# Opening of a four-layer gated cross-attention network: attention weights fetched ahead of x, x's norm taken pair by pair and turned between layer 0's weight products

## What was changed

The queue of SyncE issues layer 0's attention weights before x. The opening no longer normalises x by itself: it takes `layer_norm`, the helper that the other stages use, with statistics of a pair in two buffers, the root by a power on GpSimd, and one bank (6) for the turned pair. VectorE measures pair c-1 and normalises pair c-2 behind the blocks of chunk c; TensorE turns pair c-3 at the start of chunk c, and ScalarE stores it there; what is left of the pairs follows behind the last chunk, and scores wait for all of it. The context's transposes use banks 6 and 7, and the context's normalised transpose comes behind the keys and values of chunk 0. The product of bias and gate goes behind the norm on VectorE, so that GpSimd adds it after x has been normalised. `layer_norm` itself, of which the functions stand above (lines 135 to 220), is not changed.

```diff
@@ -233,12 +233,10 @@
     ident_zero, ident_made = sem("ident_zero"), sem("ident_made")
     ctx_normalised, ctx_turned, ctx_stored = sem("ctx_normalised"), sem("ctx_turned"), sem("ctx_stored")
     gates_made = sem("gates_made")
-    x_normalised, x_turned, x_stored = sem("x_normalised"), sem("x_turned"), sem("x_stored")
     c_in, c_norm = sb("c_in", [P, KD]), sb("c_norm", [P, KD])
     c_stats, c_mv, c_small = sb("c_stats", [P, 6]), sb("c_mv", [P, 2]), sb("c_small", [P, 3])
     c_gb, g_in = sb("c_gb", [P, 2]), sb("g_in", [P, 8])
-    stats, mv = sb("stats", [P, TILES, 6]), sb("mv", [P, TILES, 2])
-    h, t, rs = sb("h", [P, TILES]), sb("t", [P, TILES]), sb("rs", [P, TILES])
+    x_measure, x_root, x_normalise, x_turn, x_store, x_stored = layer_norm(core, ctx, sem, "open_norm")
 
     def sync(sp):
         for j in range(PAIRS):
@@ -254,14 +252,13 @@
         act.wait_ge(small_in, 80)
         nc.scalar.activation(core["gate_attn"][:, :], g_in[:, 0:4], ACT.Tanh)
         nc.scalar.activation(core["gate_ffn"][:, :], g_in[:, 4:8], ACT.Tanh).then_inc(gates_made, 1)
+        act.wait_ge(ctx_turned, 1)
+        nc.scalar.activation(core["ctx_t"][:, :], ps[:, 6, 0:P], ACT.Copy).then_inc(ctx_stored, 1)
+
+    def scalar_context(act):
         act.wait_ge(ctx_turned, 2)
-        nc.scalar.activation(core["ctx_t"][:, :], ps[:, 0, 0:P], ACT.Copy)
-        nc.scalar.activation(core["ctx_norm_t"][:, :], ps[:, 1, 0:P], ACT.Identity,
+        nc.scalar.activation(core["ctx_norm_t"][:, :], ps[:, 7, 0:P], ACT.Identity,
                              bias=c_gb[:, 1:2], scale=c_gb[:, 0:1]).then_inc(ctx_stored, 1)
-        for j in range(PAIRS):
-            act.wait_ge(x_turned, j + 1)
-            nc.scalar.activation(core["xt"][:, :, PAIR * j:PAIR * (j + 1)],
-                                 ps[:, 6 + j % 2, :].rearrange("p (c n) -> p c n", c=DC), ACT.Copy).then_inc(x_stored, 1)
 
     def gpsimd(pool):
         nc.gpsimd.memset(core["ident"][:, :], 0.0).then_inc(ident_zero, 1)
@@ -278,39 +275,33 @@
         vector_root(nc, dve, c_mv[:, 1:2], c_small[:, 0:1], c_small[:, 1:2], c_small[:, 2:3])
         nc.vector.tensor_scalar(c_norm[:, :], c_in[:, :], c_mv[:, 0:1], c_small[:, 2:3],
                                 ALU.subtract, ALU.mult).then_inc(ctx_normalised, 1)
-        for i in range(TILES):
-            if i % 2 == 0:
-                dve.wait_ge(x_in[i // 2], 16)
-            nc.vector.bn_stats(stats[:, i, :], core["x"][:, i, :])
-        dve.drain()
-        for i in range(TILES):
-            nc.vector.bn_aggr(mv[:, i, :], stats[:, i, :])
-        dve.drain()
-        vector_root(nc, dve, mv[:, :, 1], h[:, :], t[:, :], rs[:, :])
-        for i in range(TILES):
-            nc.vector.tensor_scalar(core["xn"][:, i, :], core["x"][:, i, :], mv[:, i, 0:1], rs[:, i:i + 1],
-                                    ALU.subtract, ALU.mult).then_inc(x_normalised, 1)
-        dve.wait_ge(gates_made, 1)
+
+    def measure(dve, j):
+        dve.wait_ge(x_in[j], 16)
+        x_measure(dve, j, tiles_of(core["x"]))
+
+    def normalise(dve, j):
+        x_normalise(dve, j, tiles_of(core["x"]), tiles_of(core["xn"]))
 
     def tensor(pe):
         pe.wait_ge(ident_made, 1)
         pe.wait_ge(small_in, 80)
-        nc.tensor.transpose(ps[:, 0, 0:P], c_in[:, :], core["ident"][:, :]).then_inc(ctx_turned, 1)
+        nc.tensor.transpose(ps[:, 6, 0:P], c_in[:, :], core["ident"][:, :]).then_inc(ctx_turned, 1)
+
+    def tensor_context(pe):
         pe.wait_ge(ctx_normalised, 1)
-        nc.tensor.transpose(ps[:, 1, 0:P], c_norm[:, :], core["ident"][:, :]).then_inc(ctx_turned, 1)
-        for j in range(PAIRS):
-            pe.wait_ge(x_normalised, 2 * j + 2)
-            if j >= 2:
-                pe.wait_ge(x_stored, j - 1)
-            for c in range(DC):
-                for u in range(2):
-                    last = nc.tensor.transpose(ps[:, 6 + j % 2, c * PAIR + u * P:c * PAIR + (u + 1) * P],
-                                               core["xn"][:, 2 * j + u, c * P:(c + 1) * P], core["ident"][:, :])
-            last.then_inc(x_turned, 1)
-        pe.wait_ge(x_stored, PAIRS)
-        pe.wait_ge(ctx_stored, 1)
-
-    return {"sync": sync, "scalar": scalar, "gpsimd": gpsimd, "vector": vector, "tensor": tensor}
+        nc.tensor.transpose(ps[:, 7, 0:P], c_norm[:, :], core["ident"][:, :]).then_inc(ctx_turned, 1)
+
+    def turn(pe, j):
+        pe.wait_ge(ctx_stored, 2)
+        x_turn(pe, j, tiles_of(core["xn"]), bank=6)
+
+    def store(act, j):
+        x_store(act, j, [(core["xt"], None, None)], bank=6)
+
+    return {"sync": sync, "scalar": scalar, "scalar_context": scalar_context, "gpsimd": gpsimd, "vector": vector,
+            "measure": measure, "root": x_root, "normalise": normalise, "tensor": tensor, "tensor_context": tensor_context,
+            "turn": turn, "store": store, "stored": x_stored, "ctx_stored": ctx_stored, "gates_made": gates_made}
 
 
 def stage_attention(core, a, name, width, scale, plan, following, source, out_tile, gate, bias,
@@ -392,8 +383,8 @@
             @block.sync
             def _(sp):
                 if opens:
+                    fetch(sp, plan)
                     before["sync"](sp)
-                    fetch(sp, plan)
                 fetch(sp, following)
 
             @block.gpsimd
@@ -418,6 +409,9 @@
                                             base=KEYS - 1, pattern=[[0, 1]], channel_multiplier=-1).then_inc(mask_made, 1)
                     nc.gpsimd.affine_select(out=half[:, 1:2], in_=half[:, 1:2], compare_op=ALU.is_ge, fill=0.0,
                                             base=-KEYS, pattern=[[0, 1]], channel_multiplier=1).then_inc(mask_made, 1)
+                if opens:
+                    for j in range(PAIRS):
+                        before["root"](pool, j)
                 if bias:
                     pool.wait_ge(bias_made, 1)
                 for j in range(PAIRS):
@@ -442,6 +436,8 @@
                         last = nc.tensor.transpose(ps[:, n % 2, q * P:(q + 1) * P], src, core["ident"][:, :])
                     last.then_inc(w_turned, 1)
                 pe.wait_ge(w_stored, len(turns))
+                if opens:
+                    pe.wait_ge(before["ctx_stored"], 1)
 
                 def keys_values(c):
                     if c >= 2:
@@ -452,16 +448,24 @@
                     last.then_inc(kv_ready, 1)
 
                 keys_values(0)
+                if opens:
+                    before["tensor_context"](pe)
                 for n, (c, lhs, rhs, cols, _) in enumerate(folds):
                     if n % per_chunk == 0:
                         if c + 1 < chunks:
                             keys_values(c + 1)
+                        if opens and c >= 3:
+                            before["turn"](pe, c - 3)
                         pe.wait_ge(blocks_made, c + 1)
                     if n >= 4:
                         pe.wait_ge(fold_stored, n - 3)
                     nc.tensor.matmul(ps[:, 2 + n % 4, 0:cols], lhs, rhs, start=True,
                                      stop=True).then_inc(fold_ready, 1)
                 pe.wait_ge(fold_stored, len(folds))
+                if opens:
+                    for j in range(chunks - 3, PAIRS):
+                        before["turn"](pe, j)
+                    pe.wait_ge(before["stored"], PAIRS)
                 if narrow:
                     pe.wait_ge(ctx_twice_made, 1)
                     for b in range(B):
@@ -543,11 +547,18 @@
                                          ACT.Copy).then_inc(kv_stored, 1)
 
                 store_kv(0)
+                if opens:
+                    before["scalar_context"](act)
                 for n, (c, _, _, cols, dst) in enumerate(folds):
                     if n % per_chunk == 0 and c + 1 < chunks:
                         store_kv(c + 1)
+                    if opens and n % per_chunk == 0 and c >= 3:
+                        before["store"](act, c - 3)
                     act.wait_ge(fold_ready, n + 1)
                     nc.scalar.activation(dst, ps[:, 2 + n % 4, 0:cols], ACT.Copy).then_inc(fold_stored, 1)
+                if opens:
+                    for j in range(chunks - 3, PAIRS):
+                        before["store"](act, j)
 
                 for i in range(TILES + TURN):
                     if i < TILES:
@@ -576,7 +587,7 @@
                 dve.wait_ge(weights_in, weights_total)
                 if bias and gate is None:
                     nc.vector.tensor_copy(bias_row[:, 0:1], bias_row[:, 0:1]).then_inc(bias_made, 1)
-                elif bias:
+                elif bias and not opens:
                     nc.vector.tensor_scalar(bias_row[:, :], bias_row[:, :], gate, None, ALU.mult).then_inc(bias_made, 1)
                 if narrow:
                     nc.vector.tensor_copy(ctx_twice[:, :, :, :], context[:, :].rearrange("p (b k) -> p b k", b=B)
@@ -593,6 +604,17 @@
                                 kv[:, c, kind, b, :].unsqueeze(1).to_broadcast([P, per, KEYS]),
```

(11 more changed lines are left out.)

## What the kernel has to compute

```python
def _layernorm(x, axis=-1, eps=1e-05):
    m = jnp.mean(x, axis=axis, keepdims=True)
    v = jnp.var(x, axis=axis, keepdims=True)
    return (x - m) / jnp.sqrt(v + eps)

def _L0_xattn_ref(q, kv, Wq, Wk, Wv, Wo, bo):
    NUM_HEADS = 16
    HEAD_DIM = 64
    ...
    qh = (q @ Wq).reshape(B, N, NUM_HEADS, HEAD_DIM).transpose(0, 2, 1, 3)
    kh = (kv @ Wk).reshape(B, M, NUM_HEADS, HEAD_DIM).transpose(0, 2, 1, 3)
    vh = (kv @ Wv).reshape(B, M, NUM_HEADS, HEAD_DIM).transpose(0, 2, 1, 3)
    scores = jnp.einsum('bhnd,bhmd->bhnm', qh, kh) * scale
    attn = jax.nn.softmax(scores, axis=-1)
    out = jnp.einsum('bhnm,bhmd->bhnd', attn, vh)
    out = out.transpose(0, 2, 1, 3).reshape(B, N, INNER)
    return out @ Wo + bo

x = x + jnp.tanh(g_xattn[0]) * _L0_xattn_ref(_layernorm(x, axis=-1), ctx_512, L0_xattn_Wq, ...)
x = x + jnp.tanh(g_ffn[0]) * _L0_ffn_ref(_layernorm(x, axis=-1), ...)
...
```

## The kernel as it stood

| | |
|---|---|
| time, median of 3 runs | 2205.1 us (2204.99 to 2206.41) |
| span of the profiled execution | 2207.7 us |
| TensorE busy | 1956.6 us (89% of the span) |
| VectorE busy | 1183.6 us (54%) |
| ScalarE busy | 920.2 us (42%) |
| GpSimd busy | 536.6 us (24%) |

### Its profile

The page is one execution under the profiler, slowest core; times in us unless marked ns, Lnnn a source line. Parts: engine busy times, 40 slices in busy tenths (PEclk is TensorE's granted clock), DMA queues, the critical chain, the costliest instruction groups (busy, mean ns, idle before and its releaser), DMA issues. The chain is left out here.

```text
span 2207.7 us, 34060 instructions
## 1 busy us (share of the span) xinstructions
PE 1956.6 (89%) x12515; PEld 1501.4 (68%) x12579; DVE 1183.6 (54%) x2356; ACT 920.2 (42%) x1881; POOL 536.6 (24%) x957
## 2 busy tenths in 40 slices
PE   5995996787688889999999899799899899999997
PEld 4663885576546656666666588656688688888897
DVE  4773223438726368888888634467534543223232
ACT  4221002323355568888888623233332332222232
POOL 0012322330024322222222333301223132221222
PEclk9997996589899999999999999899999899999999
DMA  3004552000033864433332130210000444655684
GB/s 99 1 1 138 167 151 53 28 18 2 1 34 92 230 168 96 96 80 82 82 83 71 38 95 1 32 41 1 15 1 1 159 142 146 196 175 159 186 283 162
DMA packets 169668, 198.94 MB, mean 90 GB/s; under 512 B 43627, under 2 KB 139906, under 8 KB 163360
## 3 DMA queue, kind: packets, MB, share of 16 engines
q1 hardware_dynamic: 157840, 183.67, 28.5%
q0 software_dynamic: 10944, 13.03, 3.2%
q10 hardware_dynamic: 720, 0.07, 0.0%
HBM read 162.45 MB, written 36.70 MB: 90 GB/s over the span
## 5 line engine op out<-in xcount | busy, mean ns | idle before, releaser
L3045 DVE TENSOR_REDUCE l3s_mx<-banks 128x1 f32<-128x1024 f32 x256 | 308.4, 1215 | 26.8 <-PE banks L2941 26.2
L1295 PE MATMUL banks<-l3f_xrt,l3f_w 128*128 128x256 f32 (+1 forms) x1536 | 275.5, 340 | 1.5 <-issue 1.5
L1295 PEld LDWEIGHTS banks<-l3f_xrt,l3f_w 128*128 128x128 f32 x1536 | 248.1, 191 | 26.9 <-issue 1.7
L2941 PE MATMUL banks<-l_stack 128*128 128x512 bf16 x960 | 250.1, 382 | 10.3 <-PEq L44 7.5
L1580 DVE TENSOR_SCALAR l3f_sg<-banks 128x256 f32<-128x256 f32 (+1 forms) x192 | 71.9, 374 | 280.1 <-PE banks L1295 280.1
L1362 ACT ACTIVATE l3f_sg<-l3f_sg 128x256 f32<-128x256 f32 (+1 forms) x192 | 72.3, 376 | 201.8 <-DVE l3f_sg L1580 201.8
L3036 ACT ACTIVATE x_features<-banks,l3s_mx 128x1024 f32<-128x1024 f32 x128 | 142.5, 1113 | 25.4 <-DVE l3s_mx L3045 24.4
L2941 PEld LDWEIGHTS banks<-l_stack 128*128 128x128 bf16 x1024 | 100.7, 98 | 75.8 <-issue 11.5
L3036 ACT ACTIVATE xn_tokens<-banks,l3s_mx 128x1024 f32<-128x1024 f32 x128 | 142.5, 1113 | 19.2 <-DVE l3s_mx L3045 19.1
L1308 PE MATMUL banks<-l3f_w,l3f_ht 128*128 128x256 f32 x624 | 138.5, 379 | 0.0
L2957 PE MATMUL banks<-ident,xn_tokens 128*128 128x128 f32 x832 | 120.5, 277 | 17.9 <-DVE l_shared L3008 9.9
(11 more groups left out here) (551 smaller groups left out, 3551.2 us busy)
## 6 DMA issues: line engine op xcount, KB each, us to landing
l3f_w<-in_L_ffn_gate_up_w_dram SPq DMA_DIRECT2D x24, 2048.0 KB, 8.3
l3f_w<-in_L_ffn_down_w_dram SPq DMA_DIRECT2D x24, 1024.0 KB, 7.5
l0f_w<-in_L_ffn_W_dram SPq DMA_DIRECT2D x16, 1024.0 KB, 7.4
l_stack<-l_q_part SPq DMA_DIRECT2D x64, 256.0 KB, 6.2
l_stack<-l_k_part SPq DMA_DIRECT2D x64, 256.0 KB, 12.4
l_q_part<-l_stack SPq DMA_DIRECT2D x24, 256.0 KB, 3.0
l_k_part<-l_stack SPq DMA_DIRECT2D x24, 256.0 KB, 3.7
l_values<-l_shared SPq DMA_DIRECT2D x16, 256.0 KB, 3.8
```

Source lines behind the costliest of these rows:

```text
L1295: last = nc.tensor.matmul(ps[:, f % 4, h * PAIR:h * PAIR + size(t)], w1_sb[:, p, dc, h * FF + f * P:h * FF + (f + 1) * P], xrt[:, p, dc, 0 ...
L2941: last = nc.tensor.matmul(ps[:, 2 * (v % SCORES) + h, :], stack[p][0][s][:, r, si * P:(si + 1) * P], stack[p][1][s][:, r, h * 512:(h + 1) ...
L3045: nc.vector.tensor_reduce(mx[:, v % RING:v % RING + 1], ps[:, 2 * (v % SCORES):2 * (v % SCORES) + 2, :].rearrange("p a n -> p (a n)"), AX_ ...
```

## A guess before measuring

One core runs stage after stage, with no overlap across phases in the first 52.6 us. Scores at 16 + 19.7 + 2 + 3 - 1 + 4 = 43.7 us, some 9 us earlier, shift the rest: 2196 us, range 2191.5 to 2200.5.

## Measured

Run time stayed within half a per cent, down by 0.41%.

The kernel after takes 2197.31 us (median of 4 runs, 2196.12 to 2198.6), the kernel before, run beside it, 2205.66 us (2204.99 to 2206.41): 8.35 us less, a ratio of 0.9959 with a 95% interval of 0.9946 to 0.9971, which stands for a gain of 6.4 to 11.9 us. The span of the profiled execution is 2196.9 us, against 2207.7.

What follows compares the result with a forecast made beforehand.

Steps and rivals of the forecast that it cites:

- Weights complete at 12.8 us: Opening loads: with weights first in the queue, layer 0's 3.28 MB are in at 12.8 us, 11 with a steeper start.
- Turns of Wq take 3.2 us: Layer 0's opening on TensorE: the turns take 3.2 us, so products begin near 16 us in place of 32.9.
- Products, with x between them, 19.7 + 2 + 3 - 1 = 23.7 us: Opening: products alone 19.7 us, VectorE work not fitting 2, TensorE's five pairs of x 3, less 1 of overlap.
- The 2 us of VectorE's work that might not fit: Opening: of VectorE's statistics and normalising (5.3 + 5.3 us, plus aggregates), some 2 us may not fit its waits.
- The lockstep: Opening's eight chunks: period grows from 2.2 to some 4.7 us, 20 us in all, giving 2212 us; slower had chance 0.03.
- A tail of three pairs of x, turned behind the last fold, 4 us: Behind the last fold: three pairs alternate turn and store through one bank, about 1.3 us each, 4 us.
- Scores near 43.7 us, 9 us earlier: End of the opening: layer 0's first scores start near 43.7 us in place of 52.59, some 9 us earlier.
- The rest of the program shifts as a block: Everything behind the first scores moves by the same some 9 us, since its loads hang on its own stages.

Runs made afterwards that it cites:

- the repeat: Both kernels, before and after, run once more with no edit on the same chip: after 2197.64 us (9 runs), before 2205.83 us (18 runs).

## Looking back

### Why the prediction was right in its total and wrong in its terms

The prediction was 2196 us, in a range of 2191.5 to 2200.5; 2197.31 was measured. The forecast gain of 9 us came out as 8.35, but not for the reasons given.

**The main cause.** Layer 0's attention weights no longer wait for x, neither in the DMA queue nor in TensorE's list, so the turns of Wq begin at 13.85 us in place of 29.75, and layer 0's attention, timed with the rest cut off, ends some 6 us earlier (6.2 us in the means). Two steps make up these 15.9 us. With x loaded first and only the interleaving kept, they began at 19.28 us: 10.5 us come from TensorE no longer turning x ahead of them, and 5.4 from the load order. The interleaving gives most of its share back: with x first, the stretch from the first keys to the first scores grew from 19.7 us to 28.2 (23.73 to 51.97), and to 26.1 in a second profile, whose clock stayed up until the scores; that kernel, cut off behind layer 0's attention, ended this part 0.4 us ahead of the kernel before. What stays is mainly the load order's share: with x first the whole kernel took 2202.5 us, against 2197.6 for the kernel after and 2205.8 for the kernel before beside it. That the load order would bring little without the interleaving, as TensorE's list would still hold x's turns ahead of Wq's, is argued from the program; no run had it alone.

Step by step:

- *Weights complete at 12.8 us by the transfer curve of the kernel before.* TensorE's wait for them ended at 13.85 us. The rate was 324, 289, 354 GB/s in the slices from 3 to 12 us, where the old curve had 199, 348, 390. Missed by 1 us. What was relied on, that the loads are served in the order of issue, held; the Trainium skill, "DMA: Bandwidth & Descriptors", section "Queues, rings and completion order", says that each DMA engine consumes a ring's descriptors in order, and the 5.4 us between the two load orders agree.
- *Turns of Wq take 3.2 us.* They took 4.2 (13.85 to 18.04) and 4.5 with x first. A product of these turns took 406 ns on average; in the kernel before it took 283. TensorE now does them before its clock has come up: they took 421 ns each up to 17.27 us, where the trace's first clock record stands, at the full level, and 273 from there on. Turns of the same form at a granted clock of 0.50 (from 1421.6 us on) take 421 ns too. Ahead of that first record the 1.00 in the rows is no measurement. In the kernel before, the same step from 421 to 273 ns stands at 27.74 us, among x's turns, which ran in part beside VectorE's normalising. The start at the lower clock is now on the path.
- *Products, with x between them, 19.7 + 2 + 3 - 1 = 23.7 us.* 18.04 to 41.61 is 23.6 us: right in sum, by luck, and not in its terms. A turned pair cost TensorE 0.44 us, so five cost 2.2 us in place of 3, and the chunk's period grew from 2.2 to 2.66 us (28.63 to 31.29). The 2 us of VectorE's work that might not fit did not come: TensorE waited for VectorE's blocks for 1.0 us in all, as before. In their place the first chunk of folds, at a granted clock of 0.53, took 3.5 us, 1.65 more than in the kernel before. The lockstep that was named as the way to a slower kernel, each chunk going through TensorE, VectorE and ScalarE one after the other in 4.7 us, did not come: VectorE's extra work fell into waits that it had, of which those for TensorE fell from 8.7 to 2.8 us.
- *A tail of three pairs of x, turned behind the last fold, 4 us.* It took 4.7 (41.61 to 46.29), 0.45 us of it because the third turn met the lower clock (1.08 us in place of 0.63). In a second profile, whose clock stayed up there, it took 4.2.
- *Scores near 43.7 us, 9 us earlier.* 46.29 us, 6.3 us earlier: the misses of 1.0 us (weights), 1.0 (turns) and 0.7 (tail) add up to it.
- *The rest of the program shifts as a block.* This step failed, and both ways. In a part of the executions TensorE's clock fell to 1.2 GHz in or behind the tail with its gaps, and the first tile of scores then took 5.4 to 6.3 us in three profiles, in place of 3.74. With everything behind layer 0's attention left out, the kernel took 193.3 to 194.8 us in six executions and 197.6 to 199.7 in seven, on two chips, against 201.8 to 203.0 before; with the gaps filled by unread transposes, 193.6 to 195.0 in all five. Five without a high one would come by chance about once in twenty times, so the gaps' part is likely, not certain. The Trainium skill, "TensorE: Matmul & The Clock Gate", section "A second HAM failure mode: psum-queue depth-cycling", tells, for another kernel, of short idle times between groups of products that make the clock swing. The profile agrees: no wait in the tail was over 0.8 us, and the granted clock averaged 0.57 from 44 to 52 us. The gaps do not bring the fall each time: in a second profile of the same kernel the same waits stood, and the clock stayed at 1.00. In later stages, too, the clock stood elsewhere, and the first two profiles differ by 7 us more there.

So layer 0 ended 6.3 us earlier in the pair of whole profiles in which the clock stayed up and 3.8 in the one in which it fell; cut off behind its attention, 6.65 us earlier with the gaps filled, and 4.4 and 1.5 in two unfilled profiles with a fall (last copy of x ending at 186.04 and 188.97 us against 190.44). The mean of the cut kernels on one chip differs by 6.2 us, write-out included. The forecast 9 us had all been meant for this part. The whole kernels differ by 8.35 us, with an interval of 6.4 to 11.9, and by 8.2 us in the repeat, with 4.6 to 10.1. So the total lies some 2 us above what layer 0 gave, but 6.2 us lies just under the first interval and inside the second: the kernel before alone ranged from 2197.9 to 2210.0 us over all its runs. Behind layer 0's attention the two pairs of profiles differ by 7.0 and 3.0 us, in stages that the change does not touch, and the largest piece of the 7.0, 3.3 us in one row of 25 products, came and went between two executions of the kernel before. That the total came out so near to the forecast is to that extent luck. That the change steers the rest of what came from behind layer 0 was not shown, and neither was the opposite; it stays open.

### To carry to other kernels

Put the loads in the order in which the first consumer can use them, and move out of the way whatever stood in front of that consumer in its engine's list; here the second alone, with x still loaded first, brought 3.4 us of the 8.2 (0.7 to 6.4 by its interval), and the first alone was not run. When work is spread into another engine's waits, look at what is left behind the last of it: a few lone turns, each waiting for a copy, cost 4.7 us here and, where the clock fell, 2.4 more at the first tile behind them; with unread transposes in the gaps none of five executions was slowed so. A small gain early in a long kernel is best timed with the rest cut off, and with the time of the write-out taken off.

### What the runs showed that was not expected

- The context's small loads, on ScalarE's own queue, were in at 10.98 us in place of 8.29, with large weight loads in place of x on the other queue, and at 7.99 with x first again. The Trainium skill, "DMA: Bandwidth & Descriptors", section "Issuing engines are not separate DMA queues", says that loads started by different engines interleave on the same DMA engines; these 2.7 us agree with it, and were hidden here, since the weights came later still.
- 22 unread transposes on TensorE, placed in gaps ahead of a wait, cost the scores nothing: with the rest cut off these began at 46.25 us with the transposes and at 46.35 in a profile without. With them none of five executions was among the high ones, some 5 us longer, that were 7 of 13 without them.
- TensorE's first long work ran at the lower clock level in all eleven profiles: 128x128 turns or products took some 420 ns up to the trace's first clock record and some 275 behind it, in the kernel before among x's turns, in the kernel after in Wq's turns or as late as the first folds (17.27 to 26.27 us).
